# Ordering the edges of a graph network: one weight for targets and sources, and side work moved off VectorE

### What is the reference?

```python
def gatv2(h, src, dst):                      # N=1250 nodes, E=20000 edges, 8 heads of 64
    xl, xr = h @ Wl, h @ Wr                  # 512 x 512
    e = einsum(leaky_relu(xl[src] + xr[dst], 0.2), att)      # one score for each edge and head
    alpha = softmax of e over the edges with the same dst
    return segment_sum(alpha * xl[src], dst) + gat_bias

h = relu(layernorm(x))
y = h + gatv2(layernorm(h)); y = y + gelu(layernorm(y) @ W1 + b1) @ W2 + b2
x = x + y
h = relu(layernorm(x))
for i in range(3):                           # graph convolutions over the same edges
    h = segment_sum(((layernorm(h) * norm_src) @ W[i])[src], dst) * norm_dst + b[i]   # relu between
return x + h
```

### What does the change do?

A batch's target and source numbers now sit side by side in the column matrix (`pick_both`, twice the width), so that one row matrix (the weight) serves both and TensorE does one matmul for a column of edges, into one bank. VectorE makes the column one-hots and the row one-hots and multiplies the targets in; ScalarE multiplies the sources into 12 of a batch's 16 columns, in place, with the source as scale, and VectorE into the other 4. `beside_pick` and the products of the folded weights go to GpSimd; the small constants stand behind the first loop, and the table of blocks of pairs behind the second.

```diff
     COUNT_AT = 5 * 512
     W1_PARTS = 2 * KC
     BATCH, QUARTET = 16, 4
+
+    BY_ACT = 3
     SHARE = BATCH
     BATCHES = (EJ - SHARE) // BATCH
     HOT = slice(EJ - SHARE, EJ)
...
         sort = in_counts()
         digit = sort.take(EJ, dt=BF16)
         digits = sort.take(HIGH, EJ, dt=BF16)
+        match_at = sort.at
         match = sort.take(HIGH * EJ, dt=BF16)
         running = sort.take(HIGH * EJ, dt=BF16)
+        match_end = sort.at
         src_in, dst_in, digit_i = sort.take(EJ, dt=I32), sort.take(EJ, dt=I32), sort.take(EJ, dt=I32)
         place, quotient = sort.take(EJ), sort.take(EJ)
         place_hi, place_lo = [sort.take(EJ, dt=FP16) for _ in range(2)]
...
         block_end, block_before, block_n, pairs, pair_end, pair_at, shift = [sort.take(NB) for _ in range(7)]
         columns_in = sort.take(P)
         x_moments, x_scale, x_shift = sort.take(2, NB, 2), sort.take(2, NB), sort.take(2, NB)
-        rings = Plan(W1_AT)
-        pick_dst, pick_src = [[rings.take(BATCH // QUARTET, P, QUARTET, dt=FP16) for _ in range(n)] for n in (3, 2)]
-        pick_col = [rings.take(BATCH // QUARTET, max(NC, EJ), QUARTET, dt=FP16) for _ in range(2)]
+
+        behind, rings = Plan(match_at, match_end, counts[:, :, :].rearrange("p b n -> p (b n)")), Plan(W1_AT)
+        pick_row = [behind.take(BATCH // QUARTET, P, QUARTET, dt=FP16) for _ in range(3)]
+        cols_words = BATCH * 2 * max(NC, EJ)
+        cols_flat = [rings.take(cols_words, dt=FP16) for _ in range(2)] + [behind.take(cols_words, dt=FP16)]
+
+        def pick_both(n, width):
+
+            return cols_flat[n % 3][R0, 0:BATCH * 2 * width].rearrange("p (g v w q) -> p g v w q", g=BATCH // QUARTET, v=2, q=QUARTET)
+        src_scale = sort.take(EJ)
         products = [ranked[:, side * KC * D:(side + 1) * KC * D] for side in range(2)]
         late = Plan(0, NG * (NB - 1) + NG + 4 * NC, scratch)
         passed, block_f = late.take(NG * (NB - 1)), late.take(NG)
...
 
         digit_counts, digit_starts, base_ready, block_sums = count("digit_counts"), count("digit_starts"), count("base_ready"), count("block_sums")
         zeros_ready, moves_ready = count("zeros_ready"), count("moves_ready")
-        hot_once, hot_src, batch_hot, picked = count("hot_once"), count("hot_src"), count("batch_hot"), count("picked")
+        hot_once, hot_dst, hot_src = count("hot_once"), count("hot_dst"), count("hot_src")
+        batch_hot, picked = count("batch_hot"), count("picked")
 
         x_averaged, x_rooted, x_scaled = ([count(f"{name}_{nth}") for nth in ("first", "second")] for name in ("x_averaged", "x_rooted", "x_scaled"))
         once_normed = count("once_normed")
...
                 for j in range(SHARE):
                     g.indirect_dma_start(out=moved[nth], out_offset=bass.IndirectOffsetOnAxis(ap=place_i[R0, j:j + 1], axis=0), in_=moving[R0, j, :],
                                          in_offset=None).then_inc(d_moved[nth], 16)
+            def beside_pick(first, end):
+
+                blocks = slice(first, end)
+                g.wait_ge(right_hi.sem, end)
+                g.tensor_tensor(xr_lo[:, blocks, :], as_float(xr_lo[:, blocks, :]), as_float(xr_hi[:, blocks, :]), ALU.subtract)
+                g.tensor_tensor(linear[:, blocks, 1, :], as_float(linear[:, blocks, 1, :]), as_float(linear[:, blocks, 0, :]), ALU.subtract).then_inc(*right_split.up(end - first))
+                g.wait_ge(twice_normed.sem, end)
+                g.wait_ge(d_bias, 32)
+                g.tensor_tensor(state[:, blocks, :], state[:, blocks, :], over(gat_bias, 1, end - first), ALU.add).then_inc(*biased.up(end - first))
+            g.wait_ge(att_split.sem, 1)
+            for side, w in enumerate((w_left, w_right)):
+                g.wait_ge(d_w[side], 16)
+                g.tensor_tensor(products[side].rearrange("p (k n) -> p k n", n=D), w, over(att_linear, 1, KC), ALU.mult).then_inc(*att_weighted.up())
             scatter(0)
+            g.wait_ge(picked.sem, BATCHES)
+            beside_pick(0, SPLIT_FIRST)
             scatter(1)
+            beside_pick(SPLIT_FIRST, NB)
 
             def gather(n, rows=None):
 
...
             def pick(nth, out_rows, width):
 
                 for j in range(EJ - SHARE):
-                    n, at = nth * BATCHES + j // BATCH, (j % BATCH // QUARTET, j % QUARTET)
+                    n, g, q = nth * BATCHES + j // BATCH, j % BATCH // QUARTET, j % QUARTET
                     if j % BATCH == 0:
+                        t.wait_ge(hot_src.sem, n + 1)
                         t.wait_ge(batch_hot.sem, n + 1)
-                    for psum, rows in ((6, pick_dst[n % 3]), (7, pick_src[n % 2])):
-                        ins_ = t.matmul(bank[0:out_rows, psum, 0:width], rows[R0, at[0], 0:out_rows, at[1]], pick_col[n % 2][R0, at[0], 0:width, at[1]],
-                                        start=(j == 0), stop=(j == EJ - SHARE - 1))
+                    ins_ = t.matmul(bank[0:out_rows, 6, 0:2 * width], pick_row[n % 3][R0, g, 0:out_rows, q], pick_both(n, width)[:, g, :, :, q],
+                                    start=(j == 0), stop=(j == EJ - SHARE - 1))
                     if j % BATCH == BATCH - 1:
                         ins_.then_inc(*picked.up())
 
...
                         a.activation(x_in[:, b, :], state[:, b, :], ACT.Identity, bias=shift, scale=scale).then_inc(*twice_normed.up())
 
 
+            def hot_sources(nth, width):
+
+                for n in range(nth * BATCHES, (nth + 1) * BATCHES):
+                    a.wait_ge(hot_dst.sem, n + 1)
+                    if n == nth * BATCHES:
+                        a.activation(src_scale[R0, :], src_half[R0, :], ACT.Copy).then_inc(*ao.up())
+                        a.wait_ge(*ao.now())
+                    for k in range(BY_ACT * QUARTET):
+                        hot, j = pick_both(n, width)[:, k // QUARTET, 1, :, k % QUARTET], n % BATCHES * BATCH + k
+                        ins_ = a.activation(hot, hot, ACT.Copy, scale=src_scale[R0, j:j + 1])
+                    ins_.then_inc(*hot_src.up())
+
             a.wait_ge(eps_ready.sem, 1)
             a.activation(deviation[:, 0, :], eps[:, :], ACT.Sqrt).then_inc(*ao.up())
             projecting = projections()
...
                         a.activation(columns[:, :], bank[:, 7, 0:VECTORS], ACT.Copy).then_inc(*columns_ready.up())
                         a.wait_ge(*columns_ready.now())
                     advance(projecting, NORM_STEPS[t - 3])
+            advance(projecting, COUNT_STEPS + LOW_STEPS - sum(NORM_STEPS))
+            hot_sources(0, EJ)
             advance(projecting, STEPS)
+            hot_sources(1, NC)
 
 
             def target_hots(m):
...
                     out_ap = r3[:, 0:half, :] if n > 2 else place[R0, :].unsqueeze(1)
                     v.tensor_tensor(out_ap, r3[:, 0:half, :], r3[:, n - half:n, :], ALU.add).then_inc(*vo.up())
                     n -= half
-                if radix == HIGH:
...
                 v.wait_ge(*vo.now())
                 divide(place_hi[R0, :], quotient[R0, :], place[R0, :], by).then_inc(*vo.up())
                 v.wait_ge(*vo.now())
...
                     if n < end:
                         if n >= 3:
                             v.wait_ge(picked.sem, n - 2)
-                        v.tensor_tensor(pick_dst[n % 3][R0, :, 0:out_rows, :], numbers(out_rows), by_four(row, n, out_rows), ALU.is_equal).then_inc(*hot_once.up())
+                        both = pick_both(n, width)
+                        v.tensor_tensor(both[:, :, 1, :, :], numbers(width), by_four(col, n, width), ALU.is_equal).then_inc(*hot_once.up())
+                        v.tensor_tensor(pick_row[n % 3][R0, :, 0:out_rows, :], numbers(out_rows), by_four(row, n, out_rows), ALU.is_equal)
                     if n > first:
-                        hot = pick_dst[(n - 1) % 3][R0, :, 0:out_rows, :]
-                        v.wait_ge(hot_src.sem, n)
-                        v.tensor_tensor(hot, hot, by_four(dst_half, n - 1, out_rows), ALU.mult).then_inc(*batch_hot.up())
+                        last = pick_both(n - 1, width)[:, BY_ACT:, 1, :, :]
+                        v.wait_ge(hot_dst.sem, n)
+                        v.tensor_tensor(last, last, by_four(src_half, n - 1, width)[:, BY_ACT:], ALU.mult).then_inc(*batch_hot.up())
                     if n < end:
-                        if n >= 2:
-                            v.wait_ge(picked.sem, n - 1)
-                        v.tensor_tensor(pick_col[n % 2][R0, :, 0:width, :], numbers(width), by_four(col, n, width), ALU.is_equal)
                         v.wait_ge(hot_once.sem, n + 1)
-                        v.tensor_tensor(pick_src[n % 2][R0, :, 0:out_rows, :], pick_dst[n % 3][R0, :, 0:out_rows, :], by_four(src_half, n, out_rows), ALU.mult).then_inc(*hot_src.up())
-
...
             def x_average(nth, g):
                 for b in range(g * TWO, (g + 1) * TWO):
...
                 v.wait_ge(*vo.now())
```

(40 more changed lines are left out.)

### What did one profiled run look like?

The page is one execution under the profiler, slowest core; times in us unless marked ns, Lnnn a source line. Parts: engine busy times, 40 slices in busy tenths (PEclk is TensorE's granted clock), DMA queues, the critical chain, the costliest instruction groups (busy, mean ns, idle before and its releaser), DMA issues.

```text
span 1225.3 us, 16011 instructions
## 1 busy us (share of the span) xinstructions
PE 1070.3 (87%) x5023; PEld 778.1 (64%) x5023; DVE 1027.7 (84%) x1459; ACT 679.4 (55%) x1264; POOL 454.9 (37%) x412
## 2 busy tenths in 40 slices
PE   3979879667676762999999997899999999999998
PEld 1568447445454542555555554788887889889896
DVE  8999999899999888999999998857677687664934
ACT  4710310477776663788888887676655664333320
POOL 2063053677777672677887871000012000000000
PEclk9989989899988785899999999899999999999999
DMA  6000000577767683567666674200000220010002
GB/s 195 36 10 7 26 19 8 142 215 207 205 200 203 188 177 104 155 203 198 196 195 196 196 191 107 82 1 26 1 18 27 59 69 18 1 43 1 1 1 85
DMA packets 43435, 122.84 MB, mean 100 GB/s; under 512 B 7838, under 2 KB 8626, under 8 KB 43352
## 3 DMA queue, kind: packets, MB, share of 16 engines
q0 software_dynamic: 29184, 93.81, 28.0%
q1 hardware_dynamic: 14168, 27.98, 6.7%
HBM read 116.13 MB, written 5.59 MB: 99 GB/s over the span
## 4 chain that ended last, share of the span: by engine, by line
PE 44%; ACT 11%; DVE 2%; issue 1%; ACTq 1%; DVEq 0%
PE bank L863 11%; PE bank L823 9%; PE bank L809 8%; PE bank L879 7%; PE bank L771 6%; ACT counts L1049 5%; PE bank L782 3%; ACT hot L936 3%; ACT arena L934 2%; ACTq L1045 1%; DVE stat L1241 0%; PE bank L615 0%; DVE w_lo L1694 0%; ACTq L1049 0%; DVE state L1652 0%
## 5 line engine op out<-in xcount | busy, mean ns | idle before, releaser
L577 POOL DMA_INDIRECT arena<-left_table,arena x352 | 374.7, 1065 | 166.6 <-issue 89.4
L771 PE MATMUL bank<-arena,hot 128*128 128x512 f32 x352 | 177.4, 620 | 0.9 <-DVE den_parts L1604 0.9
L710 PE MATMUL bank<-xr_hi,hot_t 128*128 x176 | 88.0, 500 | 70.6 <-ACT bank L1022 70.3
L863 PE MATMUL bank<-counts_r,ns 128*128 128x512 f32 (+2 forms) x720 | 137.1, 350 | 0.0
L863 PEld LDWEIGHTS bank<-counts_r,ns 128*128 128x128 f32 x720 | 125.6, 188 | 10.4
L1049 ACT ACTIVATE counts<-bank 128x1280 f32 x88 | 108.9, 1238 | 29.5 <-issue 20.8
L1512 DVE SCALAR_TENSOR_TENSOR arena<-bank,arena 128x1024 f32<-128x1024 f32 x88 | 107.7, 1224 | 17.6 <-PE bank L710 15.3
L1022 ACT ACTIVATE bank<-arena 128x1024 f32<-128x1024 f32 x88 | 90.3, 1026 | 41.7 <-DMA arena<-left_table,arena 39.1
L782 PE MATMUL bank<-arena 128*128 128x512 bf16 x528 | 112.6, 350 | 0.3 <-ACT counts L1049 0.2
L1514 DVE TENSOR_REDUCE arena<-arena 128x16 f32<-128x1024 f32 x88 | 107.4, 1220 | 3.0
L1599 DVE TENSOR_TENSOR arena<-arena 128x1024 f32<-128x1024 f32 x88 | 107.0, 1216 | 0.0
(11 more groups left out here) (252 smaller groups left out, 2226.4 us busy)
## 6 DMA issues: line engine op xcount, KB each, us to landing
arena<-left_table,arena POOLq DMA_INDIRECT x352, 3.8
arena<-in_x_dram SPq DMA_DIRECT2D x18, 256.0 KB, 5.2
arena<-in_L_gnn_W_dram SPq DMA_DIRECT2D x8, 512.0 KB, 4.7
arena<-in_L_gnn_W_dram SPq DMA_DIRECT2D x2, 1536.0 KB, 10.8
arena<-in_L_gnn_W_dram SPq DMA_DIRECT2D x3, 1024.0 KB, 5.3
left_table<-arena SPq DMA_DIRECT2D x10, 260.0 KB, 2.0
out_dram<-state SPq DMA_DIRECT2D x9, 256.0 KB
arena<-in_L_gnn_Wl_dram SPq DMA_DIRECT2D x1, 1024.0 KB, 10.1
```

What stands on the lines that cost most here:

```text
L577: g.indirect_dma_start(out=gathered[n % DEPTH][:, i, :], out_offset=None, in_=left_table, in_offset=bass.IndirectOffsetOnAxis(ap=src_of[:, ...
L710: ins_ = t.matmul(bank[:, 2 * (n % ZRING) + i, :], mine, part[:, bass.ds(at, 1), :].rearrange("p b n -> p (b n)"), start=False, stop=(part ...
L771: t.matmul(bank[:, psum, :], as_float(hot[c % 4]), w[:, i, :], start=(i == 0), stop=(i == 1))
L863: ins_ = t.matmul(bank[:, SUM_BANKS[part][k], 0:n], lhs, rhs, start=(s == 0 and half == 0), stop=(s == NB - 1 and half == 1))
```

### How fast was the old version?

| what | us |
|---|---|
| time, median of 3 runs (range) | 1225.57 (1225.17 to 1226.46) |
| the profiled execution: its time, its span | 1227.44, 1225.3 |
| busy in the span: TensorE, VectorE, ScalarE, GpSimd | 1070.3, 1027.7, 679.4, 454.9 |
| first moving loop, 68.46 to 112.56: TensorE, VectorE, ScalarE busy | 37.53, 43.11, 0.95 of 44.10 |
| second moving loop, 164.30 to 211.00: TensorE, VectorE, ScalarE busy | 40.46, 45.19, 0.00 of 46.70 |
| VectorE folds the attention weights, 19.11 to 28.16, x rows at 28.16 | 2.29 for each of two products and two sums |
| VectorE's table of blocks of pairs, 140.72 to 142.97 | 2.25 |
| VectorE's small constants, 162.47 to 163.22 | 0.75 |
| `beside_pick` on VectorE, twice | 2.82 + 0.19 + 2.82 |
| GpSimd: scatters of the second pass, first gather | 165.25 to 197.8, 220.28 |

### What was expected?

VectorE was taken to bound the two moving loops; gains of 3.5 and 4 us in the passes, 3.0 of side work and about 1 from folding, about 11.5 to 12 in all, gave 1214 us, between 1206 and 1224.

### What happened to the run time?

Run time went up by 1.9%.

The changed kernel takes 1247.49 us (median of 8 runs, 1246.20 to 1253.57) against 1224.69 us before in the same session: ratio 1.0193, 95% interval 1.0172 to 1.0214. It is slower by 22.8 us, where 11 to 12 us less were forecast. The profiled execution has a span of 1245.3 us.

A forecast was written before the change was run, and what follows sets the result against it.

The forecast's parts named there:

- GpSimd's splitting after its second scatter: Side work moved to GpSimd, before the gathers: it should end just ahead of the first gather; no cost was given.
- VectorE sets the pace: In both moving loops VectorE bounds a batch, 4.75 us before and 4.3 after, with TensorE's 16 matmuls taking 3.2 to 4.5.
- The last batch: End of each pass, ScalarE then TensorE: 38.5 + 3.9 + 3.8 = 46.2 us, gain 3.5; second pass 49 us, gain 4.
- The table of blocks and the small constants: Outside the loops, 3.0 us of VectorE's side work goes into tails where VectorE waits anyway.
- Folding the weights: Attention weights, ahead of the first loop: gives about 1 us, as GpSimd's products and the last rows of x arrive late.
- The rival named in the forecast: Both loops: ScalarE's copy at 0.46 us or more sets 5.5 us a batch, time near 1233 us; slower had 0.08.

### Why was the prediction wrong?

**The main cause.** The change moves side work of VectorE (the small halves of the projections and a bias) to GpSimd: three operations with two inputs behind the first moving loop and three more in the second. While one of them ran, a VectorE operation begun beside it did not proceed if it read two operands from SBUF, or was a cast or an operation with a scalar from SBUF to SBUF: three of them took 5.15, 5.53 and 11.80 us in place of 0.24, 0.24 and 0.52, 21.5 us more in all, on the one chain that leads to the gathers. With this work put back on VectorE the kernel took 1226.61 us in place of 1247.49; with this move alone, on the old kernel, it took 1244.81 in place of 1224.64.

By the Trainium skill, page "SBUF — State Buffer", section "Who interferes with whom", VectorE and GpSimd share one pair of SBUF ports, held for a whole instruction: a VectorE instruction with two SBUF inputs contends with a GpSimd instruction that reads SBUF, copies, casts and operations with a scalar can need the pair in their fast modes, and reductions never do. The traces agree: the cast was stretched from 0.24 to 5.53 us, the operation with two SBUF inputs from 0.52 to 11.80, and the two operations with a PSUM operand ran their 0.31; a reduction ran its 0.98 beside GpSimd in the run in which the side work began earlier.

**The step that failed: GpSimd's work was priced at nothing for VectorE.** The forecast said that "GpSimd's splitting after its second scatter should end just ahead of the first gather", and asked only when GpSimd would be done. It was done in time, at 212.44 us, 30 us ahead of the gather at 242.86. What the sum had no term for is VectorE's waiting, 21.5 us of the 34 between forecast and measurement; some 11 more lie in the two passes, as told below. The forecast also took VectorE's 5.8 us of side work in each pass as a gain, though that work lay in VectorE's wait for the last matmuls (in the old first loop these ended at 118.13 us and the side work at 118.23); with the move alone on the old kernel VectorE waited 5.52 us there instead.

**"VectorE sets the pace" and TensorE is relieved.** The forecast had 16 matmuls of twice the columns cost 3.2 to 4.5 us a batch and took 3.8 in its sum. They cost 4.7: 0.29 us for 320 columns, as much as two of 160. TensorE was not behind in the old kernel. In its first loop the two engines were even, each waiting some 0.2 us for the other in two batches; in the second TensorE ran all 288 matmuls with no gap, and VectorE waited for it:

```profile
79.38 1.49 DVE L1339 TENSOR_TENSOR arena<-counts 125x2560 f16<-125x2560 f16 x1 [0.24 <-PE bank L659]
...
170.51 46.74 PE L659 MATMUL bank<-arena 125*128 125x176 f16 x288 [7.34 <-DVE arena L1335]
...
175.82 1.63 DVE L1339 TENSOR_TENSOR arena<-counts 125x2816 f16<-125x2816 f16 x1 [0.42 <-PE bank L659]
```

Merging two matmuls into one left TensorE's time where it was, so VectorE's shorter batch (4.3 us) only bought waiting.

**The last batch.** It runs through ScalarE and TensorE in turn, as forecast, but every term of a pass was short: in the first, 41.9 us until VectorE is through, 4.6 for ScalarE's 12 copies (0.38 each, not 0.32) and 4.7 for the matmuls, not 38.5, 3.85 and 3.8. The first batch is delayed as well: TensorE idles 9.0 us at the head of the loop, 6.0 before. The passes therefore grew by 1.35 and 2.34 us, with GpSimd's work out of the way, where 3.5 and 4 less were forecast. Cutting ScalarE's part from 12 of a batch's 16 columns to 8, which shortens head and tail, took 3.6 us off the whole time. Two sums of the forecast were also off by themselves: nine times 4.3 is 38.7, not 38.5, and for the second pass the same sum gives some 50 us, not 49 (an estimate, with 1.53 and 1.14 us from start to start for operations of 2816 and 2048 elements in the old second loop, and the other terms in proportion to the columns).

**What held.** The table of blocks and the small constants, moved into the tails, gave 2.8 of their 3.0 us: counting and placing took 43.37 us without GpSimd's work beside it, 46.13 before. They were outweighed by the loops, and with the side work back on VectorE the change still stood at 1.0027 of the old time.

**Folding the weights,** forecast at 1 us, gave nothing that can be seen: the first loop starts at 68.1 to 69.7 us with GpSimd's products and at 68.1 to 68.5 without. The waiting shows here too. Beside GpSimd's two products, two small operations of VectorE with both inputs in SBUF took 1.52 and 3.08 us in place of 0.16 and ended with them:

```profile
17.76 9.16 POOL L592 TENSOR_TENSOR arena<-arena 128x2048 f32<-128x2048 f32 x2 [7.94 <-DVE arena L1468]
...
20.77 1.52 DVE L1396 SCALAR_TENSOR_TENSOR counts<-counts 128x2 f32<-128x2 f32 x1
...
23.86 3.08 DVE L1396 SCALAR_TENSOR_TENSOR counts<-counts 128x2 f32<-128x2 f32 x1
```

**The rival named in the forecast,** ScalarE at 0.46 us a copy or more, did not come about: it took 0.38 in the first loop and 0.42 in the second.

### What carries over to other kernels?

Before a two-input operation goes to GpSimd, lay its whole duration over VectorE's timeline: in this kernel every VectorE operation that began there and read two operands from SBUF, or cast or scaled within SBUF, could wait until it was over. Place it where VectorE waits or works out of PSUM: begun inside VectorE's wait for TensorE, the same work cost 14.6 us less. Ask which engine is never idle inside a loop before counting what the others save, and take the time of merged matmuls by their columns, not by their number (here 0.29 us for 320 columns, 0.15 for 160). When a batch passes through one more engine, count its part at the head and at the tail, where nothing hides it.

### What did the runs show of the hardware that was not expected?

- A VectorE operation can wait for more than one GpSimd instruction: in the changed kernel one of 704 elements waited through three of them (5.64, 0.26 and 5.56 us), while in the old kernel with the same work on GpSimd VectorE got in between them. Why the one and not the other was not tried.
- GpSimd waits for VectorE too. With this side work moved to GpSimd in the old kernel, GpSimd's operation of 40 elements took 1.25 us, 0.27 elsewhere, and ended just after a VectorE operation with two SBUF inputs; the next one of 2560 took 6.55 us in place of 5.6.
- The matmul of 320 half-precision columns that lie 8 bytes apart took 0.29 us; six of 512 columns in a row, right behind the sort, took 1.47 us together, 0.25 each, in the last row below. The clock does not explain it. The six ran at a granted clock of 1.00 (2.4 GHz), and in three other runs, at 0.50 (1.2 GHz), they took 2.74 us. The moving loop's matmuls did not follow the clock: after TensorE's wait of 9.55 us in the changed kernel's second loop, 16 of 352 columns took 5.17 us, the first 3.2 of them at 0.50, and the last 16, at 1.00, took 5.20. Whether the spacing is the reason was not tried.

```profile
212.97 5.17 PE L687 MATMUL bank<-arena,counts 125*128 125x352 f16 x16 [9.55 <-DVE arena L1374]
...
234.63 5.20 PE L687 MATMUL bank<-counts 125*128 125x352 f16 x16
...
248.62 1.47 PE L758 MATMUL bank<-arena 128*128 128x512 f16 x6 [1.29 <-DVE counts L1522]
```
